# Two of sixteen token tiles go through all experts on TensorE under a mask of weights, the rest are gathered

### What is the reference?

```python
h = _L0_tok_ref(x, ...)            # conv 100->128, then 8 layers: depthwise conv, layer norm, 128->384 gelu ->128
h = h + _L0_attn_ref(_layernorm(h), ...)                     # linear attention, 8 heads
h = h + _L0_ffn_ref(_layernorm(h), ...)

def _L0_ffn_ref(queries, ...):     # 8 heads, 8 experts of 128*128 = 16384 for each head and token
    ...
    indices = jnp.take_along_axis(all_idx, best_pos, axis=-1)
    w_down = w_down_embed[indices]
    w_up = w_up_embed[indices]
    x = jax.nn.gelu(jnp.einsum('nd,nhkd->nhk', q_tok, w_down))
    vals = x * jax.nn.softmax(best_s, axis=-1)
    return jnp.einsum('nhk,nhkd->nd', vals, w_up)
```

### Which lines change?

The 32 batches become eight groups of four. In the first seven groups the last tile of the second and of the third batch (256 tokens) is no longer gathered: a group has 14 gathered tiles, or 56 cycles in place of 64; the last group keeps 16. The gathers go from 8192 to 7296. The front stages still come 12 to a batch, so they fill 48 of the 56 cycles. The 256 tokens still get their lists of experts (eight more chunks among the 56 cycles). From these, 64 "sets" build a mask of weights over all 16384 experts: VectorE makes one-hot rows, TensorE multiplies them, ScalarE copies them out, and they are stored in HBM. In the next group, 64 "bursts" of 256 experts multiply all of them with the 256 tokens, take the gelu, multiply with the mask, and add up. The ring goes from eight to seven slots. The loop body is one group (six trips); the first group has sets and no bursts, the last one bursts and no sets.

```diff
-RING = 8
+RING = 7
+QUAD = 4
+SIZES = (4, 3, 3, 4)
+DENSE = (1, 2)
+BURSTS = NKEY // 2
+SETS = P // 4
+    def may_second(self, c, busy):
+        if self.last:
+            return c not in self.front and c < self.cycles - 4
+        return c % 2 == 0 or c < FIRST_SCATTER or c in (39, 51, 53)
...
+            def load_experts(q, i):          # sync
+                if i >= 2:
+                    sp.wait_ge(burst_made, at(3, (q - 1) * BURSTS + (i - 1)))
+                a = 2 * i
+                sp.dma_start(down[:, i % 2, :, :].rearrange("p a b -> p (a b)"), t["down_t"][:, a * P:(a + 2) * P])\
+                  .then_inc(experts_in[i % 2], 16)
+                sp.dma_start(up[:, i % 2, :, :], t["up_b"][:, a:a + 2, :]).then_inc(experts_in[i % 2], 16)
...
-            with pool.Fori(0, BATCH) as n:
-                for slot in range(SLOTS):
-                    gather(n, slot)
+            gathers(0, head_plan)
+            with pool.Fori(0, QUADS - 2) as n:
+                gathers(Count(n, 1, 1), body_plan)
+            gathers(QUADS - 1, tail_plan)
...
+            def cross(q, plan, i):           # tensor
...
+                for a in range(2):
+                    last = mm(bank_d[:, a * GROUP:(a + 1) * GROUP], down[:, i % 2, a, :], dense_q[:, :],
+                              start=True, stop=True)
+                last.then_inc(crossed, 1)
+            def gather_up(q, i):
+                pe.wait_ge(gated_d, at(4, (q - 1) * BURSTS + (i + 1)))
+                for a in range(2):
+                    last = mm(bank_d[:, 0:GROUP], up[:, i % 2, a, :], gate[:, a, :], start=(a == 0), stop=(a == 1))
+                last.then_inc(burst_made, 1)
+            def scatter(q, plan, j):
...
+                for i in range(2):
+                    last = mm(bank_d[:, i * 2 * NKEY:(i + 1) * 2 * NKEY].rearrange("p (t a) -> p t a", t=2),
+                              hot_b[:, j % 2, i, :], hot_a[:, j % 2, 2 * i:2 * i + 2, :], start=True, stop=True)
+                last.then_inc(set_made, 1)
...
                 if k is not None:            # tensor, cycle
                     variance(m, k)
+                if st == ATTN_AT:
+                    kv(m)
+                dense_begun(q, plan, c)
+                if k is not None:
                     spread_std(m, k)
...
+                if st in MLP_AT:
+                    hide(m, MLP_AT[st])
...
+                dense_done(q, plan, c)
+                if st in MLP_AT:
+                    project(m, MLP_AT[st])
+                second_begun(q, plan, c)
+                next_scores(q, plan, c + 1)
...
-                nc.scalar.preload_act_table(ACT.Exp if k == LN_ATTN else ACT.Gelu)
...
             def gelus(m, k):                 # scalar
+                nc.scalar.preload_act_table(ACT.Gelu)
...
+            def gelu_burst(q, i):
+                nc.scalar.preload_act_table(ACT.Gelu_apprx_tanh)
+                act_e.wait_ge(crossed, at(44, (q - 1) * BURSTS + (i + 1)))
+                activate(gate[:, :, :].rearrange("p a t -> p (a t)"), bank_d[:, :], ACT.Gelu_apprx_tanh)\
+                    .then_inc(gelu_done, 1)
+            def copy_set(q, j):
...
+                activate(staged[:, :, j % 4 * 4:j % 4 * 4 + 4].rearrange("p a t -> p t a"),
+                         bank_d[:, :].rearrange("p (t a) -> p t a", t=4), ACT.Copy).then_inc(set_copied, 1)
...
+            def hot_rows(q, j):              # vector
...
+                step(v.tensor_tensor(hot_a[:, j % 2, :, :], key_iota[:, :].unsqueeze(1).broadcast_to([P, 4, NKEY]),
+                                     col_a[:, 4 * seat:4 * seat + 4].unsqueeze(2).broadcast_to([P, 4, NKEY]), ALU.is_equal))
+                for i in range(2):
+                    p = 2 * seat + i
+                    last = v.tensor_scalar(hot_b[:, j % 2, i, :], key_iota[:, :], col_bw[:, 0, p:p + 1],
+                                           col_bw[:, 1, p:p + 1], ALU.is_equal, ALU.mult)
...
+            def gate_burst(q, i):
...
+                v.tensor_tensor(g, g, mask[:, i // 2 % 2, :, a:a + 2, :].rearrange("p u a t -> p a u t"), ALU.mult)\
+                    .then_inc(gated_d, 1)
+            def add_burst(q, i):
...
+                    v.tensor_tensor(dense_acc[:, :], dense_acc[:, :], bank_d[:, 0:GROUP], ALU.add)\
+                        .then_inc(burst_added, 1)
...
+            def cycle(q, plan, c):
...
+                dots(q, 2 * c)
...
+                second_gated(q, plan, c - 1)
+                dots(q, 2 * c + 1)
...
+                pair_last(q, plan, c)
+                second_added(q, plan, c - 1)
...
+                apply(q, 2 * c)
...
+                dense_gated(q, plan, c)
+                if c in plan.lists:
+                    lists(q, plan.lists[c][4] + CHUNKS)
...
+                apply(q, 2 * c + 1)
...
+                dense_added(q, plan, c)
+                if st in MLP_AT:
+                    add_mlp(m, MLP_AT[st])
```

More of the change, by code:

```diff
@@ L61 @@
 ATTN_AT = LAYERS + 2
-TURN_AT = 1
[L65 to L78, removed]
+QUAD = 4
+QUADS = BATCH // QUAD
@@ new lines @@
+SIZES = (4, 3, 3, 4)
+DENSE = (1, 2)
+GTILES = sum(SIZES)
+GSLOTS = GTILES * PH
+LISTS = QUAD * TILES * CHUNKS
+GROUP = len(DENSE) * P
+BURSTS = NKEY // 2
+SETS = P // 4
+STAGED = 16
+TURN_AT = 1
+assert GSLOTS % RING == 0 and LISTS % 2 == 0
+DENSE_LISTS = {14: (0, 0), 15: (0, 1), 18: (0, 2), 19: (0, 3), 30: (1, 0), 31: (1, 1), 34: (1, 2), 35: (1, 3)}
+DENSE_COPY = {12: 0, 24: 1}
+DENSE_SOFT = {20: 0, 36: 1}
+PREP = {21: 0, 37: 1}
+FIRST_SCATTER = 22
+LAST_SCATTER = FIRST_SCATTER + len(DENSE) * SETS // 2
@@ new lines, with __init__ @@
+class Plan:
+    def __init__(self, dense, last):
+        self.dense, self.last = dense, last
+        sizes = (TILES,) * QUAD if last else SIZES
+        self.tiles = [(b, i) for b in range(QUAD) for i in range(sizes[b])]
+        self.cycles = len(self.tiles) * CHUNKS
+        self.slots = len(self.tiles) * PH
+        starts = [CHUNKS * sum(sizes[:b]) for b in range(QUAD + 1)]
+        self.front = {starts[b] - TILES * CHUNKS + st: (b, st)
+                      for b in range(1, QUAD if last else QUAD + 1) for st in range(STAGES)}
+        self.lists, self.extra, place = {}, {}, 0
+        for c in range(self.cycles):
+            g = c // CHUNKS + 1
+            if g < len(self.tiles) or not last:
+                self.lists[c] = (self.tiles[g] if g < len(self.tiles) else (QUAD, 0)) + (g, c % CHUNKS, place)
+                place += 1
+            if not last and c in DENSE_LISTS:
+                self.extra[c] = DENSE_LISTS[c] + (place,)
+                place += 1
+        self.first, self.second = {}, {}
+        if not last:
+            for c in range(FIRST_SCATTER, LAST_SCATTER):
+                self.first[c] = ("sets", 2 * (c - FIRST_SCATTER))
+            for c, d in PREP.items():
+                self.second[c] = ("turn", d)
+        if dense:
+            i = 0
+            for c in range(self.cycles - 1):
+                busy = c in self.first
+                if not busy and i < BURSTS:
+                    self.first[c] = ("burst", i)
+                    i += 1
+                if c not in self.second and i < BURSTS and self.may_second(c, busy):
+                    self.second[c] = ("burst", i)
+                    i += 1
+            for c in range(self.cycles - 2, self.cycles):
+                if c not in self.first and i < BURSTS:
+                    self.first[c] = ("burst", i)
+                    i += 1
+            assert i == BURSTS
+            self.end = self.cycles - 1
+            assert self.end not in self.first and self.end not in self.second
+            self.first[self.end] = ("end", 0)
+        self.held, holder = {}, None
+        for c in range(self.cycles):
+            kind, i = self.first.get(c, (None, 0))
+            for piece in ((kind, i), (kind, i + 1) if kind == "sets" else (None, 0), self.second.get(c, (None, 0))):
+                if piece[0] in ("burst", "sets", "turn"):
+                    self.held[piece] = holder
+                    holder = (piece[0], piece[1] + 1)
+    def may_second(self, c, busy):
+        if self.last:
+            return c not in self.front and c < self.cycles - 4
+        return c % 2 == 0 or c < FIRST_SCATTER or c in (39, 51, 53)
@@ L247, in _, with store @@
                 sp.dma_start(dst, src).then_inc(loaded, 16)
[L249 to L252, removed]
-            def load(m):
[L255 to L262, removed]
+            def store(q, plan, g):
+                b, i = plan.tiles[g]
+                sp.wait_ge(out_ready, at(1, q * GTILES + (g + 1)))
+                sp.dma_start(out[at(0, q * QUAD + b), i * P:(i + 1) * P, :], outt[:, g % 2, :])\
+                  .then_inc(out_free[g % 2], 16)
@@ new lines, in moves @@
+            def moves(q, plan):
+                if plan.dense:
+                    sp.wait_ge(set_stored, at(7, q * (16 * GROUP // STAGED)))
+                    for i in range(2):
+                        load_experts(q, i)
```

(146 more changed lines are left out.)

613 lines of the change are left out of this document (402 added, 211 removed).

### What does the profiler show before the change?

One profiled execution on the slowest core, in us unless ns is written; L12 is line 12 of the kernel. 1 busy time (PEld: TensorE's weight loads), 2 busy tenths in 40 slices (PEclk: granted clock), 3 DMA queues, 4 the chain that ended last, 5 costly groups with the idle time before them and its releaser, 6 DMA issues.

```text
span 10569.1 us, 128444 instructions
## 1 busy us (share of the span) xinstructions
PE 7201.6 (68%) x25922; PEld 4934.0 (47%) x25922; DVE 7020.5 (66%) x40276; ACT 4099.6 (39%) x8873; POOL 7837.3 (74%) x8212
## 2 busy tenths in 40 slices
PE   8776666776667776667766677766677666776652
PEld 6554444554445544445544455444455444554430
DVE  3666666666666666666666666666666666666665
ACT  3443333443334433344433344333344333443331
POOL 1777777777777777777777777777777777777777
PEclk7888777887778887778877788777788777888765
DMA  1333333333333333333333333333333333333333
GB/s 36 107 106 107 107 107 107 106 107 106 106 107 106 106 106 107 107 106 106 107 106 106 107 107 106 107 107 107 106 106 107 107 107 107 106 106 107 107 106 101
DMA packets 418466, 1104.95 MB, mean 105 GB/s; under 512 B 134801, under 2 KB 151570, under 8 KB 417042
## 3 DMA queue, kind: packets, MB, share of 16 engines
q0 software_dynamic: 393216, 1074.27, 35.4%
q1 hardware_dynamic: 24210, 19.84, 0.7%
HBM read 1085.18 MB, written 8.39 MB: 103 GB/s over the span
## 4 chain that ended last, share of the span: by engine, by line
POOL 70%; issue 22%; PE 4%; DVE 2%; ACT 1%; POOLq 1%; DMA 1%; SPq 0%; ACTq 0%; DVEq 0%
POOL ring L307 70%; DMA ring<-in_experts,expert 1%; DVE ring L937 1%; PE bank_b L387 0%; PE bank_c L407 0%; PE bank_a L375 0%; PE bank_c L375 0%; POOLq L300 0%; POOLq L304 0%; PE bank_u L484 0%; PE bank_b L396 0%; PE bank_s L465 0%; POOLq L303 0%; PE bank_c L425 0%; PE bank_c L396 0%
## 5 line engine op out<-in xcount | busy, mean ns | idle before, releaser
L307 POOL DMA_INDIRECT ring<-in_experts,expert x8192 | 7835.1, 956 | 2717.3 <-issue 2472.9
L937 DVE CUSTOM_DVE_ANT_0 ring<-ring,tok 128x128 f32<-128x128 f32 x8192 | 1828.1, 287 | 1818.3 <-DMA ring<-in_experts,expert 1699.0
L484 PE MATMUL bank_u<-ring,ident 128*128 128x512 f32 x2048 | 1517.9, 851 | 1585.6 <-ACT ring L650 1113.1
L640 ACT ACTIVATE tanh<-tanh_in 128x16 f32<-128x16 f32 x512 | 110.4, 216 | 4146.8 <-DVE tanh_in L945 4146.8
L650 ACT ACTIVATE ring<-ring,val 128x128 f32<-128x128 f32 x4096 | 1284.0, 388 | 503.4 <-DVE val L956 500.0
L484 PEld LDWEIGHTS bank_u<-ring,ident 128*128 128x128 f32 x2048 | 474.3, 263 | 1849.7 <-ACT ring L650 1211.9
L965 DVE SCALAR_TENSOR_TENSOR acc<-ring,val,acc 128x128 f32<-128x128 f32 x3584 | 1012.8, 344 | 13.8
L387 PE MATMUL bank_b<-mean_w,square 128*128 128x1 f32 x3072 | 481.2, 277 | 676.2 <-ACT square L589 674.3
L465 PE MATMUL bank_s<-score_w,qc 128*128 128x512 f32 x1024 | 692.8, 766 | 266.2 <-ACT tok L656 236.1
L387 PEld LDWEIGHTS bank_b<-mean_w,square 128*128 128x128 f32 x3072 | 452.1, 225 | 883.4 <-ACT square L589 879.2
L375 PE MATMUL bank_a<-h,dw 128*128 128x256 f32 x3584 | 853.0, 389 | 0.2
(11 more groups left out here) (159 smaller groups left out, 10221.7 us busy)
## 6 DMA issues: line engine op xcount, KB each, us to landing
ring<-in_experts,expert POOLq DMA_INDIRECT x8192
out<-outt SPq DMA_DIRECT2D x128, 64.0 KB, 2.1
xin<-in_x SPq DMA_DIRECT2D x32, 200.0 KB
w<-in_w SPq DMA_DIRECT2D x2, 1536.0 KB
ring<-in_keys SPq DMA_DIRECT2D x1, 512.0 KB
ring<-in_ffn_wq SPq DMA_DIRECT2D x1, 512.0 KB
ring<-in_embed_w SPq DMA_DIRECT2D x1, 350.0 KB, 2.8
wkv<-in_wkv SPq DMA_DIRECT2D x1, 128.0 KB
```

What stands on the lines that cost most here:

```text
L307: pool.indirect_dma_start(ring[:, slot % RING, k, :], None, t["experts"], bass.IndirectOffsetOnAxis(ap=expert[:, tile % 2, col:col + 1], a ...
L484: mm(bank_u[:, :].rearrange("p (k d) -> p k d", d=DIM), ident[:, :], ring[:, slot % RING, ON_DVE:TOPK, DIM:2 * DIM], start=(head == 0), st ...
L937: s = step(v.tensor_tensor_reduce(ring[:, r, k, 0:DIM], ring[:, r, k, 0:DIM], tok[:, tile % 2, 0:DIM], 1.0, 0.0, ALU.mult, ALU.add, d[:, c ...
```

### How fast was the old version?

| | |
|---|---|
| timed, median of three | 10577.69 us |
| profiled execution, span | 10569.1 us |
| GpSimd busy | 7837.3 us (74%) |
| TensorE busy / weight loads | 7201.6 us (68%) / 4934.0 us (47%) |
| VectorE busy | 7020.5 us (66%) |
| ScalarE busy | 4099.6 us (39%) |
| chain that ended last | GpSimd 70%, issue 22%, TensorE 4%, VectorE 2% |

### What was expected?

GpSimd's gather issue was taken to set the pace: 896 fewer gathers save 1127 us, to 9450 us; 230 us for TensorE's additions in 288 front cycles gives 9680 us, range 9450 to 9930.

### Did it help?

The edit saved 6.7% of the run time.

The kernel takes 9870.12 us (median of four runs, 9866.41 to 9877.67) where the one before took 10577.84 us in the same runs: a ratio of 0.9331, with a 95% interval of 0.932 to 0.9342. It is faster by 708 us, inside the range and 190 us above the time that was predicted.

What follows compares the result with a forecast made beforehand.

Steps and rivals of the forecast that it cites:

- the 230 us charged to TensorE: Body groups: TensorE's added products lengthen layer cycles to about 21 us; 0.8 us charged to each of 288 front cycles.
- GpSimd's pace sets the time: Gathers: at 1.258 us each, removing 896 is worth 1127 us, to 9450 us, if GpSimd paces every cycle.
- VectorE's additions fit into its waiting for rows: VectorE: bursts and sets add 147 us a group, 2.6 us a cycle, under its 3.3 us row wait per cycle.
- seven slots carry little over from one cycle to the next: Gather ring: seven slots even out little between cycles, with front stages filling 48 of 56; no separate size given.
- ScalarE has room: ScalarE: 9.95 us busy in a layer cycle, leaving room for the gelus and their 1.28 us table loads.
- The strongest way to slower: Four-engine burst chain stretches 288 front cycles by 5 us each, adding 1440 us, to 10890 us; slower overall 0.05.

### Why was the prediction right in kind and 190 us too low?

The change makes the kernel faster because GpSimd, which issues the gathers one after the other, has 896 of 8192 fewer to issue. With all the work on the dense tokens left out, the kernel took 9458.01 us, 1120 us less than before. The work on the dense tokens gives 412 us of that back, in two parts. With only the lists of the dense tiles left out it took 9605.01 us: 265 us are the eight cycles of a group that make two chunks of lists, in groups whose cycles also hold bursts (the products of 256 experts with the dense tokens): in the first group, which has the second chunks and no bursts, leaving the lists out changed nothing (1145.5 us with them, 1146.8 without). The other 147 us are slower gathers: 979 ns each against 959, the time between them being the same. That 9870 us lies inside the range is partly luck: the 230 us charged to TensorE were for something that cost nothing by itself, and neither of the two costs that came was in the sum.

- **That GpSimd's pace sets the time, and 896 gathers are worth 1127 us, to 9450 us.** Right: 9458.01 us with nothing added.
- **That VectorE's additions fit into its waiting for rows.** Right for the burst cycles: without the second chunks, cycles with a layer and two bursts last 19.8 to 20.9 us, GpSimd's pace. In the cycles with sets (which build the mask), taking the 512-wide compare out, 44 us of VectorE a group, left GpSimd's waiting for slots as it was (278.6 against 285.4 us). But the sum had bursts and sets only: a second chunk of lists is another 4.5 us of VectorE in its cycle.
- **That TensorE's additions stretch every front cycle of the body by 0.8 us, 230 us in all.** This step failed, in place and in size. With the lists of the dense tiles left out, TensorE is full in the burst cycles (19.87 us of 19.90, at a granted clock of 1.00), but these are no longer than GpSimd's pace. The loss sits in eight cycles of 56, where a second chunk of lists is made. In cycles 14 and 15, for example, TensorE, which works in order, stands before the scores until VectorE has emptied the bank (3.32 us), then runs at a granted clock of 0.57 for 7.6 us; VectorE then waits 4.32 us for TensorE's next burst product; and the two cycles take 54.5 us where they take 39.7 without. How the 265 us divide over all eight cycles between these waits, the clock and the chunk's own work was not measured. The prediction summed the engines' work by cycle and left out that the dense tiles' lists, which had cycles of their own before, now share eight cycles with other chunks. Their work is not new, but their place is; no run moved them to another. TensorE's additions count beside them: two products of four left out of each burst gave back 115 us, for 340 us of TensorE work, and GpSimd's waiting for slots fell from 285.4 to 195.6 us.
- **That seven slots carry little over from one cycle to the next.** Right that the ring matters little: with eight it took 9807.17 us, 63 us less, and GpSimd waited for lists instead.
- **That ScalarE has room.** Right: 13.3 us busy in a 19.9 us cycle with two bursts.

The strongest way to slower was that a burst's chain through four engines stretches all 48 front cycles of a body group by 5 us. Stretching of that size came in eight of them, by 3 to 8 us on average over the body groups against the kernel without the dense tiles' lists, and the second chunk was what set it off.

### What carries over to other kernels?

When work moves off the engine that sets the pace, ask of each cycle which added piece makes an in-order engine wait for the last thing that another engine does in the cycle before; a sum of busy times by engine does not show it. A long cycle costs little where the cycles around it have room to catch up, and costs time where they have none. To spread work over cycles by such dependencies, and not only by load, is what this suggests; no run here tried it. And do not take the pace of an indirect gather as fixed: beside 512-wide VectorE operations with both inputs in SBUF it took 1056 to 1082 ns here, and 960 otherwise.

### What did the runs show of the hardware?

- An indirect gather of 128 rows is held up by a VectorE operation that reads both inputs from SBUF: 448 products of 0.69 us, 309 us in all, cost the gathers 81 us more than the same products with one input from PSUM. A gather that overlapped one took 1056 ns on average with both inputs in SBUF, and 960 with one in PSUM, as much as the gathers that overlapped none.
- A wait of 3.3 us on TensorE cost more than itself: behind it the granted clock was 0.57 over 7.6 us, in which fourteen products of 256 columns took 5.21 us; without the wait, at 1.00, they took 3.29 us.
